# Attention and feed-forward layer: base weights converted to bf16 during attention, earlier row loads and bias split, and 8 KB runs for the projections' loads

## The diff under test

- The base weights are cast to bf16 once, in `stage_attn`: 288 loads of 256 KB (32 of the output weights, 256 of the base weights), nine to a unit, a GpSimd cast of each, and 128 stores of 256 KB to an internal tensor `wbb_d`. `stage_f` loads 512 KB of bf16 from there in a ring of 7, without casts. To make room, `probs` goes from 7 to 6 buffers and the product with v is delayed less; the row sums and the division of a unit come one step earlier.
- `stage_o` issues the load of row tile t+3 ahead of the stores of tile t, which move two iterations behind; `xn` has three buffers; transposes, router and gates run further behind the projection. The split of the output bias into two bf16 halves moves to `stage_qkv`.
- x and the projections' weights are laid out by the host so that a 1 MB load has 8 KB runs.

```diff
-SUM_AT, DIV_AT = 2, 3
+SUM_AT, DIV_AT = 1, 2
...
+    x_r = K["x_in"].ap()
+    w_r = [K[n].ap() for n in ("wkT", "wqT", "wvT")]
...
+                    sp.dma_start(vstg[w % 6], w_r[w % 2][g, :, :]).then_inc(d_w.sem(w), 16)
...
-                sp.dma_start(bvb[:], K["c_bvB"].ap()).then_inc(d_b, 16)
+                    sp.dma_start(wstg[dc % 2][:],
+                                 w_r[2][dc // 4, :, (dc % 4) * 512:(dc % 4) * 512 + 512]).then_inc(d_wv.sem(dc), 16)
...
-                    sp.dma_start(chunks(xstg[n % 3], 4), x_r[:, 4 * g:4 * g + 4, tok:tok + 512]
-                                 ).then_inc(d_x.sem(n), 16)
+                    sp.dma_start(xstg[n % 3][:], x_r[tok // 512, g, :, :]).then_inc(d_x.sem(n), 16)
...
+                    if n == 8:
+                        sp.dma_start(bvb[:], K["c_bvB"].ap()).then_inc(d_b, 16)
+                        sp.dma_start(bof, K["c_bo"].ap()).then_inc(d_bo, 16)
+                    if n == 16:
+                        for i in range(2):
+                            sp.wait_ge(s_bo, 1 + 2 * i)
+                            sp.dma_start(K["bo_d"].ap()[i, :, :], bo2[i]).then_inc(d_bo, 16)
...
+        return max(2, (9 - kp) // 2 if kp < 4 else 0)
 
...
-        probs = [sb("probs%d" % i, [128, 1024], BF16) for i in range(7)]
+        wf = [sb("wf%d" % i, [128, 512], F32) for i in range(2)]
+        wb = [sb("wb%d" % i, [128, 1024], BF16) for i in range(2)]
+        probs = [sb("probs%d" % i, [128, 1024], BF16) for i in range(6)]
...
+
+                def load_wf(n):
+
+                    wait_pos(sp, s_wc, n - 1)
+                    if n < 32:
+                        src = K["woT"].ap()[(n // 8) * 128:(n // 8) * 128 + 128,
+                                            (n % 8) * 512:(n % 8) * 512 + 512]
+                    else:
+                        c, dc = (n - 32) // 32, n % 32
+                        src = K["wbT"].ap()[dc * 128:dc * 128 + 128, c * 512:c * 512 + 512]
+                    sp.dma_start(wf[n % 2][:], src).then_inc(d_wf.sem(n), 16)
+
+                def store_wb(m):
+
+                    sp.wait_ge(s_wc, 32 + 2 * m + 2)
+                    sp.dma_start(K["wbb_d"].ap()[m // 16, :, (m % 16) * 1024:(m % 16) * 1024 + 1024],
+                                 wb[m % 2][:]).then_inc(d_wb.sem(m), 16)
 
...
+                        if n >= 35 and n % 2:
+                            store_wb((n - 35) // 2)
+                store_wb(127)
+                for m in (126, 127):
+                    d_wb.wait(sp, m)
 
             @blk.gpsimd
...
-                    pool.tensor_copy(wo_bf[:, c * D + hh * 1024:c * D + hh * 1024 + 1024],
-                                     wstgo[:]).then_inc(s_wo, 1)
+                for n in range(32):
+                    d_wf.wait(pool, n)
+                    pool.tensor_copy(wo_bf[:, n * 512:n * 512 + 512], wf[n % 2][:]).then_inc(s_wc, 1)
+                for n in range(32, 288):
+                    m = (n - 32) // 2
+                    d_wf.wait(pool, n)
+                    if n % 2 == 0:
+                        d_wb.wait(pool, m - 2)
+                    pool.tensor_copy(wb[m % 2][:, (n % 2) * 512:(n % 2) * 512 + 512], wf[n % 2][:]
+                                     ).then_inc(s_wc, 1)
 
             @blk.tensor
             def _(pe):
...
                                        AF.Exp).then_inc(s_exp, 1)
                     if s % 16 == SUM_AT and s >= 16:
                         sum_out(s // 16 - 1)
...
         ar_bf = sb("ar_bf", [128, 32 * 136], BF16)
         xt = [sb("xt%d" % i, [128, D], F32) for i in range(3)]
-        xn = [sb("xn%d" % i, [128, D], BF16) for i in range(2)]
...
+                sp.dma_start(bo2[0:2, :].rearrange("i (p n) -> i p n", n=128), K["bo_d"].ap()
+                             ).then_inc(d_bo, 16)
+                load_x(1)
                 for n in range(4):
                     wait_pos(sp, s_arc, n - 1)
                     sp.dma_start(chunks(arst[n % 2], 8), ar_r[:, 8 * n:8 * n + 8, :]
                                  ).then_inc(d_ar.sem(n), 16)
-                sp.wait_ge(s_bo, 3)
-                sp.dma_start(bo2[1:2, :], bolo).then_inc(d_bo, 16)
-                load_x(1)
-                sp.wait_ge(d_bo, 16)
                 load_x(2)
                 sp.dma_start(bBb[:], K["c_bB"].ap()).then_inc(d_c, 16)
-                for t in range(NT):
-                    sp.wait_ge(s_te, 4 * t + 4)
-                    sp.dma_start(x2T_d.ap()[t, :, :], x2t[t % 2][:]).then_inc(d_xt.sem(t), 16)
-                    sp.wait_ge(s_xr, 4 * t + 4)
-                    sp.dma_start(x2r_d.ap()[t, :, :], xr[t % 2][:]).then_inc(d_xr.sem(t), 16)
-                    load_x(t + 3)
+                for i in range(NT + 2):
+                    load_x(i + 3)
+                    if i >= 2:
+                        t = i - 2
+                        sp.wait_ge(s_xr, 4 * t + 4)
+                        sp.dma_start(x2r_d.ap()[t, :, :], xr[t % 2][:]).then_inc(d_xr.sem(t), 16)
+                        sp.wait_ge(s_te, 4 * t + 4)
+                        sp.dma_start(x2T_d.ap()[t, :, :], x2t[t % 2][:]).then_inc(d_xt.sem(t), 16)
                 sp.wait_ge(s_he, NT)
                 sp.dma_start(K["hs_d"].ap(), hsT[:]).then_inc(d_hs, 16)
...
                     for j in range(8):
                         i = pe.transpose(ptr[n % 2][:, j * 128:j * 128 + 128],
...
-                            if c > 1:
-                                ranks(t - 2, c // 2 - 1)
-                    if 2 <= t < NT + 2:
-                        ranks(t - 2, 3)
+                        k = 4 * t + c // 2 - 9
+                        if c % 2 and 0 <= k < 4 * NT:
+                            turn(k // 4, k % 4)
+                        if c % 2 and 0 <= k - 1 < 4 * NT:
+                            ranks((k - 1) // 4, (k - 1) % 4)
...
+                            keep_hs(t - 5)
+                        if c == 5 and 3 <= t < NT + 3:
+                            gate_a(t - 3)
                     if t < NT:
                         mean_var(t)
-                    if 2 <= t < NT + 2:
-                        gate_a(t - 2)
...
                     act.wait_ge(s_ln, 4 * t + 4)
                     act.wait_ge(s_r, 8 * t + 8)
-                    wait_pos(act, s_tr, 4 * (t - 1))
-                    wait_pos(act, s_xr, 4 * (t - 1))
+                    wait_pos(act, s_tr, 4 * (t - 2))
...
-                for t in range(NT + 2):
-                    if t >= 2:
-                        copy_out(t - 2)
+                for t in range(NT + 3):
+                    for k in range(4 * t - 9, 4 * t - 5):
+                        if 0 <= k < 4 * NT:
+                            copy_out(k)
+                        if k == 4 * t - 7 and t >= 3:
+                            gate_exp(t - 3)
...
     d_br = Ring(nc, "f_dbr", 2)
     d_hs = nc.alloc_semaphore("f_dhs")
     s_br = nc.alloc_semaphore("f_br")
...
-        wst = [sb("wst%d" % i, [128, 1024], F32) for i in range(4)]
+        wbf = [sb("wbf%d" % i, [128, 2048], BF16) for i in range(NR)]
...
-                        sp.dma_start(chunks(wst[n % 4], 2),
-                                     wb_r[:, 2 * g:2 * g + 2, c * 512:c * 512 + 512]
-                                     ).then_inc(d_w.sem(n), 16)
+                    wait_pos(sp, s_wu, 4 * (n - NR) + 4)
...
-                    d_w.wait(pool, n)
-                    wait_pos(pool, s_wu, 2 * n + 2 - NR)
-                    s = (2 * n) % NR
-                    pool.tensor_copy(wbf[:, s * 512:s * 512 + 1024], wst[n % 4][:]).then_inc(s_wc, 1)
 
...
-                    if t == active[s][0] and dc % 2 == 0:
-                        pe.wait_ge(s_wc, n // 2 + 1)
+                    if t == active[s][0] and dc % 4 == 0:
...
-                           wbf[:, (n % NR) * 512:(n % NR) * 512 + 512], dc == 0, False)
+                           wbf[n // 4 % NR][:, (n % 4) * 512:(n % 4) * 512 + 512], dc == 0, False)
...
     K = {}
-    K["x_in"] = di("xrot", [D, NK], F32)
-    for n, sh in (("wqT", [D, 512]), ("wkT", [D, 512]), ("wvT", [D, 512]), ("woT", [512, D]),
...
+    K["wbb_d"] = nc.dram_tensor("wbb_d", [8, 128, 32 * 512], BF16, kind="Internal")
+    K["bo_d"] = nc.dram_tensor("bo_d", [2, 32, 128], BF16, kind="Internal")
...
+        return C(a.reshape(8, 4, 128, 512).transpose(0, 2, 1, 3).reshape(8, 128, 2048))
+
     consts = {
...
         m = dict(consts)
-        m["xrot"] = xrot
+        m["xrot"] = np.stack([by_features(xrot[:, 512 * s:512 * s + 512]) for s in range(8)])
```

More of the change, by code:

```diff
@@ L79, in stage_qkv @@
     kT, V, qT = K["kT"], K["V"], K["qT"]
-    x_r = dram_chunks(K["x_in"])
-    w_r = [dram_chunks(K[n]) for n in ("wkT", "wqT", "wvT")]
+    x_r = K["x_in"].ap()
+    w_r = [K[n].ap() for n in ("wkT", "wqT", "wvT")]
     xbf = K["OT"]
@@ L97, in stage_qkv @@
     d_b = nc.alloc_semaphore("p_db")
+    d_bo = nc.alloc_semaphore("p_dbo")
+    s_bo = nc.alloc_semaphore("p_bo")
     with ExitStack() as st:
@@ L105, in stage_qkv @@
```

(169 more changed lines are left out.)

## What the kernel has to compute

```python
def _L0_attn_ref(x, Wqk_w, Wqk_b, Wv_w, Wv_b, Wo_w, Wo_b):   # x (4, 4096, 4096), H = 8, E = 64
    qk = (x @ Wqk_w.T + Wqk_b).reshape(b, n, H, E, 2)
    q, k = qk[..., 0], qk[..., 1]
    v = (x @ Wv_w.T + Wv_b).reshape(b, n, H, E)
    scores = jnp.einsum('bhqd,bhkd->bhqk', q, k)
    attn = softmax(scores, axis=-1) / sqrt(512)
    out = jnp.einsum('bhsl,bhlv->bhsv', attn, v)
    return out @ Wo_w.T + Wo_b
def _L0_ffn_ref(x, W_base, b_base, W_router, A_stack, B_stack):   # xf (16384, 4096)
    probs = softmax(xf @ W_router.T)
    topk_p, topk_i = top_k(probs, 2)            # 2 of 8 experts, renormalised: combine
    h = jnp.einsum('nd,erd->ner', xf, A_stack) * combine[..., None]
    lora_out = jnp.einsum('ner,eor->no', h, B_stack) * 2.0
    return xf @ W_base.T + b_base + lora_out
x = layernorm(x + attn(x))
x = layernorm(x + ffn(x))
```

## Where the time went without the edit

| What | us |
|---|---|
| time, median of 3 (lowest, highest) | 2940.74 (2918.84, 3056.15) |
| the profiled execution: time, span of the slowest core | 2918.52, 2916.9 |
| TensorE matmul busy (85% of the span) | 2481.7 |
| VectorE, ScalarE, GpSimd busy | 1145.9, 815.9, 715.1 |
| spans of the eight cores, lowest to highest | 2901.2 to 2916.9 |

### Its profile

The page is one execution under the profiler, slowest core; times in us unless marked ns, Lnnn a source line. Parts: engine busy times, 40 slices in busy tenths (PEclk is TensorE's granted clock), DMA queues, the critical chain, the costliest instruction groups (busy, mean ns, idle before and its releaser), DMA issues. The chain is left out here.

```text
span 2916.9 us, 36056 instructions; the slowest of 8 cores (2901.2 to 2916.9 us)
## 1 busy us (share of the span) xinstructions
PE 2481.7 (85%) x11664; PEld 1117.5 (38%) x11664; DVE 1145.9 (39%) x1477; ACT 815.9 (28%) x1380; POOL 715.1 (25%) x519
## 2 busy tenths in 40 slices
PE   5999999989999999999556665479999597999994
PEld 2444344424444444443233333134444243444441
DVE  1002100058888888887545544011211221121132
ACT  0010000017777777777333333000000100000011
POOL 1232333350000000000242333243222133322233
PEclk9999999979999999999788788699999798999997
DMA  9866866641101000000443444995444889644487
GB/s 281 237 151 180 254 199 190 209 105 28 28 28 28 28 6 6 7 8 5 146 173 148 162 175 185 308 308 169 142 151 151 275 285 305 195 146 150 150 267 269
DMA packets 183380, 454.84 MB, mean 156 GB/s; under 512 B 11793, under 2 KB 20129, under 8 KB 170017
## 3 DMA queue, kind: packets, MB, share of 16 engines
q1 hardware_dynamic: 177010, 407.97, 44.2%
q10 hardware_dynamic: 6192, 44.57, 4.3%
HBM read 376.46 MB, written 67.63 MB: 152 GB/s over the span
## 5 line engine op out<-in xcount | busy, mean ns | idle before, releaser
L29 PE MATMUL pf<-wbf,x2T 128*128 128x512 bf16 x4096 | 940.5, 387 | 130.9 <-POOL wbf L882 126.8
L29 PEld LDWEIGHTS pf<-wbf,x2T 128*128 128x128 bf16 x4096 | 403.7, 99 | 647.0 <-issue 188.8
L460 DVE TENSOR_REDUCE racc<-sS 128x1 f32<-128x1024 f32 x512 | 611.7, 1222 | 69.7 <-PE sS L29 59.6
L504 ACT ACTIVATE probs<-rb 128x512 bf16<-128x512 f32 x1024 | 547.1, 599 | 165.1 <-PE rb L29 164.3
L882 POOL CAST wbf<-wst 128x1024 bf16<-128x1024 f32 x320 | 338.7, 1063 | 718.3 <-PE pf L29 483.3
L946 DVE TENSOR_TENSOR r<-pf,r 128x512 bf16<-128x512 f32 x128 | 86.0, 672 | 853.7 <-PE pf L29 850.2
L29 PE MATMUL pp<-OT,w_bf 128*128 128x512 bf16 x1536 | 361.5, 388 | 45.6 <-DVE w_bf L199 39.3
L29 PE MATMUL rb<-qe,kTa 128*128 128x512 bf16 x1024 | 320.4, 379 | 47.4 <-ACT probs L504 46.0
L29 PE MATMUL sS<-kTa,qm 128*128 128x512 bf16 x1024 | 312.2, 388 | 21.5 <-DVE racc L460 13.9
L29 PE MATMUL a<-probs,V 128*128 128x512 bf16 x1024 | 288.6, 379 | 0.2 <-ACT probs L504 0.2
L139 POOL CAST OT<-xstg 128x2048 bf16<-128x2048 f32 x96 | 181.7, 1893 | 411.4 <-PE pp L29 252.7
(11 more groups left out here) (67 smaller groups left out, 1079.0 us busy)
## 6 DMA issues: line engine op xcount, KB each, us to landing
wst<-wbT SPq DMA_DIRECT2D x320, 512.0 KB, 4.8
xstg<-xrot SPq DMA_DIRECT2D x96, 1024.0 KB, 7.3
xt<-xrow SPq DMA_DIRECT2D x16, 2048.0 KB, 11.7
out<-ost ACTq DMA_DIRECT2D x32, 1024.0 KB, 11.6
x2T_d<-x2t SPq DMA_DIRECT2D x16, 1024.0 KB, 3.9
x2r_d<-xr SPq DMA_DIRECT2D x16, 1024.0 KB, 6.8
x2T<-x2T_d SPq DMA_DIRECT2D x32, 512.0 KB, 10.3
V<-wkT SPq DMA_DIRECT2D x8, 1024.0 KB, 19.6
```

Source lines behind the costliest of these rows:

```text
L29: return pe.matmul(o, l, r, start=st, stop=sp, skip_group_check=True)
L460: dve.reduce_max(racc[:, (q % 2) * 8 + c:(q % 2) * 8 + c + 1], S[i % 2][:], AX.X, negate=True).then_inc(s_sr, 1)
L504: act.activation(probs[s % 7][:, k * WE:k * WE + WE], R[(s * WE2 + k) % NE][:], AF.Exp).then_inc(s_exp, 1)
```

## Measured

The edit saved 9.0% of the run time.

| | before | changed |
|---|---|---|
| median of 4 runs (lowest, highest), us | 2932.11 (2918.84, 3056.15) | 2775.25 (2664.04, 2963.86) |
| profiled execution: time, span of the slowest core | 2918.52, 2916.9 | 2666.87, 2665.3 |
| PE busy, share of the span | 2481.7, 85% | 2413.9, 91% |

The ratio of changed to before is 0.9104, with a 95% interval of 0.9046 to 0.9162; it compares executions in which both halves of the chip ran at the same clock, and the medians do not. The profiled executions differ by 251.6 us.

The account below looks back on a forecast made before the run. The prediction took TensorE, with gaps in three of four stages, to bound the kernel: 2918 - 130 (feed-forward) - 105 (output) - 10 (projections) = about 2673 us. It forecast 2675 us, 8 in 10 between 2615 and 2750.

Parts of the forecast that it names:

- forecast 105 us: Output stage: row loads issued early end most of VectorE's 145.7 us wait, looser order helps; 105 us off 425.
- forecast 130 us: Feed-forward stage: half the bytes and no cast close TensorE's gaps; 1092 us becomes about 960, a gain of 130 us.
- the dense matmul work, 907 us: Feed-forward stage: 4224 matmuls fed without a gap at full clock, 215 ns each, need 907 us.
- the allowance of 50 us: Feed-forward stage: 50 us kept for filling at the start and the last tiles' norm and store.
- forecast no change: Attention: casts hardly disturb VectorE; TensorE at 67 of 73 us, so smaller ring and earlier sums count zero.
- forecast 10 us: Projections: the first slice is DMA-bound, longer runs save about 10 us there; later steps are full.
- The rival, nine weight loads holding up the query loads: Attention: query loads queue behind nine weight loads; one by one, 39 us per unit, about 490 us added, 3160 us; slower 0.03.

## Review

### Why the prediction was right, and where its terms were off

The forecast was 2675 us by a gain of 245 us; the profiled execution took 2666.87 us, and the stages gained 253 us between them. The main cause is two unrelated gaps in TensorE's work closing: in the output stage the loads of x no longer stand behind stores (131 us, of which the load order alone gave 102 when it was the only edit to the kernel before), and the feed-forward stage reads half the weight bytes with no cast (100 us, all of which went when the f32 path, with its buffers, was put back). The stages did not disturb each other: with an edit in one, the others kept their times within about 4 us, so the gains add.

That the total came within 8 us is in part luck: the feed-forward stage gave 30 us less than forecast, the output stage 26 and attention 13 more. One thing no term of the forecast held: with less idle time TensorE's granted clock was higher too, 0.91 of full speed in the output stage where it had been 0.82, and 0.96 in the feed-forward stage where it had been 0.92, and the same matmuls were busy for 27 and 21 us less. That the clock did this is read from the windows; no run changed it alone.

- **Output stage: forecast 105 us, measured 131.** The mechanism was right. In the kernel before, SyncE issued the load of tile t+3 only after the transposed tile t had been copied out, about when its rows were needed, and VectorE waited 145.7 us for rows. With the loads early that wait is gone. The load order alone gave 102 us, so the term of 105 was about right for the loads and held too little for the rest: it named the looser order, but not the bias split. The other 29 us came with the bias split, the looser order and the third buffer, and by the waits: TensorE waited 21.1 us for the low half of the bias with the load order alone and 8.0 us in the changed kernel, and 25.8 and 2.8 us ahead of the transposes of the gates; its wait ahead of the router's matmuls grew from 25.7 to 40.5 us. These edits were not run one by one.
- **Feed-forward: forecast 130 us, measured 100.** The forecast took the dense matmul work, 907 us, and added 50 us for filling and for the end. The mechanism was right: 126.8 us of waiting behind the cast fell to 49.1 us behind loads. The step that failed is the allowance of 50 us. At 215.8 ns for each of 4224 matmuls the dense work is 912 us, so the stage of 1006 us still has 94 us beside it. On the slowest core the parts are 65.9 us of idle time, 18 us from the last matmul to the end, and what is left, about 12 us, of matmuls at a reduced clock. Of the idle time some 41 us fall in the first 81 us after the last gate transpose, where the first tiles, the next tiles, the residuals and the weights are all loaded: in that stretch the DMA engines were 0.95 busy at 305 GB/s, and the granted clock was 0.71 of full speed, a mix of 1.2 and 2.4 GHz. Fewer weight bytes do not remove the tiles' own bytes. The kernel before already showed this: the same 81 us held 45.6 us of idle time there, and 18.5 us lay behind its last matmul, so most of this loss could have been read from its trace.
- **Bytes or the cast?** Doubling the loads without a cast brought the stage to 1094.5 us, with the ring cut to four buffers; four buffers alone made it 1036.9 us. So the bytes cost 58 us at equal buffering (with runs of 8 KB in place of 4 KB), and the lead of the loads 31 us. With the f32 path it was 1108.9 us; what the cast's hand-over costs beside bytes, lead and the length of the runs (2 KB there, 8 KB in the doubled loads) was not measured apart. The Trainium skill, DMA: Bandwidth & Descriptors, section Specifications, gives about 358 GB/s as the limit of HBM for one core; the trace agrees, with 355 GB/s at a DMA share of 1.00 in a window of 50 us of the doubled run, on the slowest core, and 359 GB/s in one on another core.
- **Attention: forecast no change, measured 12.7 us.** That the 288 casts and their traffic would not disturb it was right: without the base weights' casts attention took 746.0 us, the same as with them. The step that failed counted zero for the new schedule, since TensorE was at 67 of 73 us: with the old sums and delays put back it took 759.1 us. The few gaps that TensorE had did shrink: its wait for ScalarE's exponentials fell from 46.0 to 39.1 us, and VectorE's waiting for scores from 59.6 to 41.5 us. How the rest of the 12.7 us comes about is open. The Trainium skill, GPSIMD Engine Reference, section Key points, says that GpSimd shares SBUF interfaces with VectorE and contends with its two-port modes or instructions with two SBUF inputs. The maxima read PSUM, and took 1222 ns on average in either kernel, which agrees.
- **Projections: forecast 10 us, measured 9.** Only part is the cause that was named, the 8 KB runs: with the old layout of 2 KB runs put back the stage took 605.1 us, against 599.9 with 8 KB runs and 609.2 before. About 5 us are the layout; the other 4 may be the value bias's load, which no longer stands first in the queue, and that was not tried.
- **The rival, nine weight loads holding up the query loads, did not happen.** A load landed in 3.4 us with two in flight, and a slice of 73 us held 29 casts, the nine to each unit of 23.3 us that were asked for.

### What to carry to other kernels

When an engine waits for a load that landed quickly, look at what stands ahead of its issue in the same queue: a load behind a wait for a store's data is late however fast it is, and moving its issue alone gave 102 us here. Convert a weight once, in a stage whose DMA and GpSimd are idle, if later stages read it several times; then size what is left of the stage from its filling and its end, since those keep the bytes of everything else. In a stage where two engines are each about 90% busy, a change of schedule of one step is worth a term of its own.

### What the runs showed of the hardware

With the DMA engines 0.98 to 1.02 busy, between 40 and 80 us, the eight cores of the kernel before moved 312 to 322 GB/s each in 2 KB runs; the changed kernel moved 332 to 344 GB/s in 8 KB runs, and with the 2 KB runs put back 315 to 321 GB/s. The Trainium skill, DMA: Bandwidth & Descriptors, section Specifications, gives 512 B as the least transfer for full rate; here runs four times as long as that were still about 5% below runs of 8 KB, and the measurement decides. The layout with 8 KB runs of x also puts the 1 MB of a load into one block, and whether the length of the runs or this does it was not tried.
